# Prefix sums of a linear attention: two rounded passes over split key-value products

## Chip, cores and metric
One core of a Trainium2 chip. The metric is the time of one execution in microseconds of device time, lower is better. Engines are called by their names: TensorE (PE in the rows), VectorE (DVE), ScalarE (ACT), GpSimd (POOL), and SyncE (SP), which only issues transfers.

## What is computed
2048 tokens (2 sequences of 1024) of 128 channels go through a layer with a linear attention and a small mixture of 4 experts, then through a layer that sends each token to 2 of 8 experts. The change lies in the attention:

```python
kv = k_phi[..., :, None] * v[..., None, :]     # 16 heads of 8 x 8
kv_prefix = jnp.cumsum(kv, axis=1)             # along the tokens
k_prefix = jnp.cumsum(k_phi, axis=1)
num = jnp.einsum('bthd,bthdm->bthm', q_phi, kv_prefix)
denom = jnp.sum(q_phi * k_prefix, axis=-1, keepdims=True)
attn = num / (denom + 1e-06)
```

## The kernel before, in words
The tokens stand in 16 tiles of 128, four tiles to a block; eight tiles are one sequence. The first layer runs as a software pipeline of 23 steps s = 0 to 22, written out by hand once for each engine. Step s works on attention tile s (for s below 16), on the projections of the next block, on the layer norms of the block before, and from s = 7 on also on one pair of block and expert of the small mixture (`ups`, `silus`, `downs`). With b, f = divmod(s, 4), f says what else a step holds. Each engine executes its own list strictly in order; semaphores tie the lists together.

The path of a tile t through the engines:
- VectorE, `outer(t)` (L833): 128x1152 products of keys and values into `kv[:, t % 2]`, 1024 columns for the numerator and 128 for the denominator. It is issued in step t-1, ahead of `attend(t-1)`, except in steps with f = 3 from s = 7 on, where it comes behind it.
- TensorE, `prefix(t)` (L1266 to L1282): the triangle `tri` times the 1024 columns of `kv`, as two fp32 products of 512 columns into two PSUM banks, then three narrow products (the state of the keys and values, the query times the state, the triangle times the last 128 columns). The query's product waits for ScalarE's `qT_evac(t)`.
- VectorE, `attend(t)` (L835): multiplies the two banks by the query (L842), sums (L854), divides (L862 to L868). The banks are free for the next tile when L842 is done.
- TensorE transposes the result (`att_transpose`, last in its step), ScalarE copies it out (`attT_evac`, among the last of its step).

`warm`, `transposes`, `mix_logits` and the like fill TensorE's list around this. In steps with f = 0 the stretch ahead of `prefix` holds the 16 products of `downs`; in the others `downs` comes behind `prefix`.

GpSimd's list in a step holds, in this order: `rotate_sum` (f = 3), `inv_std(1, b-1)` and `inv_std(0, b+2)` (f = 2), `residual3` (f = 0), `inv_std(2, b-3)` (f = 1), `difference` (f = 3), then `split(s)`, then `scatters` (f = 2). `inv_std(1, b-1)` makes the factors with which ScalarE's `xhat2(b-1)` normalises the block before (L462, output `xm`); in steps with f = 2 from s = 10 on `xhat2` stands ahead of `silus(0)` and `qT_evac` in ScalarE's list.

`high_part(k)` on ScalarE (L473, last in its step) and `split(k)` on GpSimd (L381) cut the up-projection weights of both mixtures into a rounded high part and a low part, in steps 0 to 7, so that these products run as three rounded passes (`fp32r`) in place of fp32. The weights of the second mixture go to `wuh` and `wul`.

Of the kernel before, what the change touches and what calls it, by code (L numbers as in the profile page):

```python
# [32 lines left out]
P = 128  # L33
# [33 lines left out]
def block_kernel(nc, x, small, proj, wmod, w1, w2, b2, w_up, w_down, const, cmask, out):  # L67
    with ExitStack() as ctx:
# [46 lines left out]
        kv = sb("kv", [P, 2, CH])  # L115
        qp = sb("qp", [P, CH])
# [21 lines left out]
        zero = wuh[:, 0:2, :].bitcast(F32).rearrange("p e f -> p (e f)")  # L138
# [23 lines left out]
        second = sb("second", [P, E2, BT])  # L162
        trash = sb("trash", [P, E2, BT])
        addr = sb("addr", [P, 4, BT])
        in_first = sb("in_first", [P, E2, BT])
        row_w = sb("row_w", [P, E2, BT])
        back_i = sb("back_i", [P, E2, BT], U32)

        back = wide[:, 0:TILES * 2 * D].rearrange("p (k t d) -> p k t d", t=TILES, k=2)

# [3 lines left out]
        def rows(e):  # L174
# [20 lines left out]
        kv_ready, cum_ps, tail_ps, qT_ps, qT_ready, cum_read, tail_read, state_ready, att_ready, attT_ps, attT_ready = (  # L195
            sem(n) for n in ("kv_ready", "cum_ps", "tail_ps", "qT_ps", "qT_ready", "cum_read", "tail_read",
# [150 lines left out]
        def _(pool):  # L347
# [57 lines left out]

            def scatter(k, t):
                g.indirect_dma_start(out=(line1, line2)[k],  # L407
                                     out_offset=bass.IndirectOffsetOnAxis(dest_i[:, t, k:k + 1], 0),
                                     in_=h3r[:, t, :], in_offset=None).then_inc(scattered[k], 16)
# [8 lines left out]
            inv_std(0, 1)  # L418
            for s in range(STEPS):
                b, f = divmod(s, BT)  # L420
                if f == 3 and b >= 2 and live(b + 1):
                    rotate_sum(b + 1)
                if f == 2 and live(b - 1):
                    inv_std(1, b - 1)
                if f == 2 and b < 2:
                    rotate_sum(b + 1)
                if f == 0 and live(b - 3):
                    residual3(b - 3)
                if f == 1 and live(b - 3):
                    inv_std(2, b - 3)  # L430
                if f == 2 and live(b + 2):
                    inv_std(0, b + 2)
                if f == 3 and live(b):
                    difference(b)
                if s < 2 * E1:
                    split(s)
                if f == 2 and live(b - 4):
                    scatters(b - 4)
# [13 lines left out]
        def _(act):  # L452
# [20 lines left out]
            def high_part(k):  # L473

                act.wait_ge(wst_in[k // E1], 16)
                if k == E1:
                    act.wait_ge(zeroed, 16 * (E2 + BT))
# [42 lines left out]
            def phi_exp(blk):  # L520
                act.wait_ge(rot_ready, blk + 1)
                if blk >= 1:
                    act.wait_ge(phi_ready, blk)
                a_.activation(rot_b[:], phi[:, blk % 2], ACT.Exp)
                a_.activation(qk[:], phi[:, blk % 2], ACT.Relu).then_inc(exp_ready, 1)

# [48 lines left out]
            def silu(u):  # L575

                e = u // FC
                act.wait_ge(up_ps, u + 1)
                if e >= 2:
# [14 lines left out]

            xhat(0)
# [13 lines left out]
            a_.activation(qk[:, 1:], phi[:, 0, 1:], ACT.Relu).then_inc(exp_ready, 1)  # L609
            for s in range(STEPS):  # L610
# [67 lines left out]
                if s < 2 * E1:  # L678
                    high_part(s)
            route_exps(LAST - 1)  # L680
# [16 lines left out]
        def _(dve):  # L697
# [360 lines left out]
            def slot_kinds():  # L1058

                slot = c_sb[:, None, C_SLOT:C_SLOT + BT].broadcast_to([P, E2, BT])  # L1060
                step(v.tensor_tensor(second[:], slot, count[:, :, None].broadcast_to([P, E2, BT]), ALU.is_ge))
                after()
                step(v.scalar_tensor_tensor(trash[:], second[:], -float(TOKENS),
# [146 lines left out]
        def _(pe):  # L1210
# [55 lines left out]
            def prefix(t):  # L1266
# [3 lines left out]
                pe.wait_ge(kv_ready, t + 1)  # L1270
                claim(B_KV, cum_read, t + 1)
                claim(B_KV + 1, cum_read, t + 1)
                mm(ps[:, B_KV, :], tri, kv_[:, 0:512])
                mm(ps[:, B_KV + 1, :], tri, kv_[:, 512:1024]).then_inc(cum_ps, 1)
# [301 lines left out]
```

## Time and profile before

| what | value |
|---|---|
| time, median of 3 runs | 367.1 us (366.33 to 368.52) |
| the profiled execution's own time | 368.22 us |
| its span, first to last instruction | 366.4 us |
| TensorE busy | 277.0 us (76%) |
| VectorE busy | 242.5 us (66%) |
| ScalarE busy | 148.3 us (40%) |
| GpSimd busy | 120.8 us (33%) |
| mean granted TensorE clock | 0.879 of full |

Busy shares are means over stages with different limits; the rows further down go by stage. The clock is given as a share of TensorE's full speed: 1.00 is 2.4 GHz, 0.5 is 1.2 GHz. "Idle before" an instruction is the time in which its engine had nothing running, with the instruction that ended the wait. Steps 0 to 6 run from about 20 to 84 us of the span, steps 7 to 15 from about 84 to 195, steps 16 to 22 to about 246; then come routing, the second mixture and the store.

### The profile page before, as it was taken

What the parts mean: (1) busy time and instruction counts of PE and PEld (TensorE: products, weight loads), DVE (VectorE), ACT (ScalarE), POOL (GpSimd) and SP (SyncE); (2) the same over time, 40 slices, a digit from 0 to 9 for tenths busy, and PEclk for the clock granted to TensorE, in tenths of its full rate; (3) what the DMA queues carried; (4) which work ended last, traced back from release to release, by engine and by line L of the source; (5) the groups of instructions that cost most, each with busy time, mean ns of one, the idle gap of its engine ahead of it and who ended that gap; (6) DMA issues with size and microseconds to landing.
All of it is one profiled execution on the core that took longest, in us unless ns stands there. A gap on an engine that the chain in (4) does not pass through costs nothing.

```text
span 366.4 us, 4940 instructions
## 1 busy us (share of the span) xinstructions
PE 277.0 (76%) x1586; PEld 215.6 (59%) x1586; DVE 242.5 (66%) x735; ACT 148.3 (40%) x278; POOL 120.8 (33%) x145
## 2 busy tenths in 40 slices
PE   1767658758599899989999989999120699999910
PEld 1423324435477687658777878879020489999910
DVE  2469999977869986599758834956761244564315
ACT  3750442437825447243553665442020073453200
POOL 3101171155100202413002353317456604664740
PEclk9986965985899999999999999999755579999975
DMA  7993003000020000000000000001012454221128
GB/s 239 404 386 163 1 1 116 0 0 0 17 100 0 2 0 3 2 2 0 0 2 1 2 29 31 1 3 60 15 44 63 143 177 118 67 72 37 52 83 296
DMA packets 15241, 25.02 MB, mean 68 GB/s; under 512 B 2032, under 2 KB 10352, under 8 KB 14448
## 3 DMA queue, kind: packets, MB, share of 16 engines
q1 hardware_dynamic: 12592, 19.41, 15.9%
q0 software_dynamic: 2048, 4.25, 3.5%
q10 hardware_dynamic: 576, 1.05, 0.8%
q8 instruction: 13, 0.21, 0.2%
q14 instruction: 12, 0.10, 0.1%
HBM read 15.16 MB, written 11.68 MB: 73 GB/s over the span
## 4 chain that ended last, share of the span: by engine, by line
PE 49%; DVE 26%; issue 7%; ACT 6%; DMA 5%; POOL 4%; SPq 1%; POOLq 0%; DVEq 0%; ACTq 0%
PE ps L1222 45%; DVE nd L854 3%; DVE qp L842 3%; DVE kv L833 2%; PE ps L1243 2%; POOL line L407 2%; DVE acc L931 2%; DMA wide<-chosen 1%; DMA wmod_sb<-in_wmod 1%; ACT hid L582 1%; DMA phi<-line 1%; DVE st L719 1%; PE ps L1486 1%; DVE rden L862 1%; POOL rstd L373 1%
## 5 line engine op out<-in xcount | busy, mean ns | idle before, releaser
L1222 PE MATMUL ps<-w_sb,hid 128*128 128x128 f32 x512 | 59.9, 276 | 0.7 <-DVE acc L931 0.7
L1222 PEld LDWEIGHTS ps<-w_sb,hid 128*128 128x128 f32 x512 | 58.8, 192 | 1.8 <-DVE acc L931 0.9
L582 ACT ACTIVATE hid<-ps,s_sb 128x512 f32<-128x512 f32 x64 | 43.2, 686 | 27.7 <-PE ps L1222 27.1
L1222 PE MATMUL ps<-kv,c_sb 128*128 128x512 f32 (+1 forms) x96 | 43.4, 566 | 5.3 <-DVE qp L842 4.3
L407 POOL DMA_INDIRECT line<-h3r,dest_i x32 | 31.3, 978 | 23.4 <-DVE dest_i L1049 14.7
L1222 PE MATMUL ps<-h2h,w1h 128*128 128x512 f32 x80 | 37.0, 463 | 0.5 <-ACT hid L582 0.3
L1222 PE MATMUL ps<-h2l,w1h 128*128 128x512 f32 x80 | 32.5, 406 | 0.0
L1222 PE MATMUL ps<-h2h,w1l 128*128 128x512 f32 x80 | 32.3, 404 | 0.0
L1222 PEld LDWEIGHTS ps<-wd_sb,hid 128*128 128x128 f32 x256 | 29.7, 192 | 0.9 <-ACT hid L274 0.2
L1222 PE MATMUL ps<-wd_sb,hid 128*128 128x128 f32 x256 | 30.0, 275 | 0.0
L1222 PEld LDWEIGHTS ps<-kv,c_sb 128*128 128x128 f32 x96 | 18.6, 215 | 18.8 <-issue 17.1
L842 DVE TENSOR_TENSOR qp<-ps,phi 128x1024 f32<-128x1024 f32 x16 | 19.5, 1220 | 14.6 <-PE ps L1222 14.5
L369 POOL TENSOR_SCALAR ve<-mv 128x4 f32<-128x4 f32 x12 | 2.9, 246 | 67.3 <-DVE mv L722 67.1
L274 ACT ACTIVATE hid<-ps 128x512 f32<-128x512 f32 x32 | 19.2, 599 | 11.2 <-PE ps L1222 8.5
L931 DVE SCALAR_TENSOR_TENSOR acc<-ps,gwp,acc 128x128 f32<-128x128 f32 x64 | 18.0, 344 | 8.5 <-PE ps L1222 8.2
L447 POOL DMA_INDIRECT chosen<-xh,back_i x16 | 15.4, 961 | 22.0 <-DVE xh L1195 18.3
L833 DVE TENSOR_TENSOR kv<-phi,vx 128x1152 f32<-128x1152 f32 x16 | 21.7, 1354 | 0.3
L854 DVE TENSOR_REDUCE nd<-qp 128x144 f32<-128x1152 f32 x16 | 21.5, 1345 | 0.1
L690 ACT ACTIVATE h2h<-ps 128x512 fp32r<-128x512 f32 x8 | 4.8, 598 | 39.2 <-PE ps L1486 39.2
L385 POOL TENSOR_TENSOR w1l<-wst,w1h 128x512 fp32r<-128x512 f32 x8 | 10.1, 1282 | 28.9 <-ACT w1h L480 28.8
L1222 PEld LDWEIGHTS ps<-h2h,w1h 128*128 128x128 f32 x80 | 15.7, 196 | 5.6 <-issue 3.3
L447 POOL DMA_INDIRECT chosen<-xm,back_i x16 | 15.3, 958 | 10.1 <-DVE xm L1195 6.5
(202 smaller groups left out, 534.8 us busy)
## 6 DMA issues: line engine op xcount, KB each, us to landing
line<-wuh SPq DMA_DIRECT2D x8, 262.0 KB, 12.8
line<-line SPq DMA_DIRECT2D x8, 262.0 KB, 3.3
phi<-line SPq DMA_DIRECT2D x8, 262.0 KB, 3.0
wd_sb<-in_w_down SPq DMA_DIRECT2D x1, 2048.0 KB, 12.2
chosen<-wuh SPq DMA_DIRECT2D x4, 512.0 KB, 11.4
wst<-in_w_up SPq DMA_DIRECT2D x2, 1024.0 KB, 5.5
x_sb<-in_x SPq DMA_DIRECT2D x4, 256.0 KB, 6.6
wst<-in_w SPq DMA_DIRECT2D x1, 1024.0 KB, 7.9
```

The source lines that it names most:

```text
L274: nc.scalar.activation(hid[:, e % 2, c, :], ps[:, 2 + c, :], ACT.Gelu).then_inc(ehid_ready, 1)
L385: g.tensor_tensor(lo, wst[:, k % E1, :], hi.bitcast(F32), ALU.subtract).then_inc(w_split, 1)
L407: g.indirect_dma_start(out=(line1, line2)[k], out_offset=bass.IndirectOffsetOnAxis(dest_i[:, t, k:k + 1], 0), in_=h3r[:, t, :], in_offset= ...
L447: g.indirect_dma_start(out=chosen, out_offset=bass.IndirectOffsetOnAxis(back_i[:, e, j:j + 1], 0), in_=xstage(e)[:, j, :], in_offset=None) ...
L582: a_.activation(hid[:, e % 2, u % FC, :], ps[:, B_UP[u % 2], :], ACT.Silu, bias=s_sb[:, c:c + 1]).then_inc(hid_ready, 1)
L690: a_.activation(h2h[:, e % 2, :], ps[:, e % 2, :], ACT.Copy).then_inc(rowsT_hi, 1)
L833: v.tensor_tensor(o_, k_, v_, ALU.mult).then_inc(kv_ready, 1)
L842: v.tensor_tensor(qp[:, 0:DH * D].rearrange("p (m c) -> p m c", m=DH), ps[:, B_KV:B_KV + 2, :].rearrange("p b (m c) -> p (b m) c", m=4), q ...
L854: a = step(v.tensor_reduce(nd[:, 0, :], qp[:].rearrange("p (c d) -> p c d", d=DH), AX.X, ALU.add))
L931: last = v.scalar_tensor_tensor(acc[:, j, :], ps[:, mix_bank(e), j * D:(j + 1) * D], gwp[:, e // E1 % 2, c:c + 1], acc[:, j, :], ALU.mult, ...
L1222: return m.matmul(o, l, r, start=start, stop=stop)
L1243: last = m.transpose(ps[:, bank, j * P:(j + 1) * P], src[:, j], ident)
```

## The change
ScalarE writes a copy of the 1024 columns of `kv`, rounded to `fp32r` (`kv_high_part`), GpSimd the difference of `kv` and that copy (`kv_low_part`), and TensorE multiplies a rounded triangle by both, two passes for each bank. The last 128 columns stay as they were. The two parts lie in `wul` and `wuh`, so the second mixture's weights are split in steps 16 to 19 in place of 4 to 7, the zeros come from `hid`, and four small tensors of the second mixture lie in `acc`.

```diff
+        tri_r = sb("tri_r", [P, P], F32R)
+        kv_hi, kv_lo = (w[:].rearrange("p e f -> p (e f)").rearrange("p (i n) -> p i n", i=2) for w in (wul, wuh))
-        zero = wuh[:, 0:2, :].bitcast(F32).rearrange("p e f -> p (e f)")
+        zero = hid[:, 0, 0:2, :].rearrange("p e f -> p (e f)")
...
+            def kv_low_part(t):
+                pool.wait_ge(kv_high, t + 1)
+                kv_ = kv[:, t % 2, 0:DH * D]
+                g.tensor_tensor(kv_lo[:, t % 2, :], kv_, kv_hi[:, t % 2, :].bitcast(F32), ALU.subtract) \
+                    .then_inc(kv_low, 1)
...
             inv_std(0, 1)
+            kv_low_part(0)
             for s in range(STEPS):
...
                 if f == 3 and live(b):
                     difference(b)
-                if s < 2 * E1:
+                if s + 1 < TILES:
+                    kv_low_part(s + 1)
+                if s < E1:
                     split(s)
+                if TILES <= s < TILES + E1:
+                    split(s - TILES + E1)
                 if f == 2 and live(b - 4):
                     scatters(b - 4)
...
                 if k == E1:
-                    act.wait_ge(zeroed, 16 * (E2 + BT))
+                    act.wait_ge(tail_ps, TILES)
...
+            def kv_high_part(t):
+                act.wait_ge(kv_ready, t + 1)
+                a_.activation(kv_hi[:, t % 2, :], kv[:, t % 2, 0:DH * D], ACT.Copy).then_inc(kv_high, 1)
...
                 act.wait_ge(up_ps, u + 1)
+                if u == 0:
+                    act.wait_ge(zeroed, 16 * (E2 + BT))
...
+            a_.activation(tri_r[:], tri, ACT.Copy).then_inc(tri_ready, 1)
             xhat(0)
...
             a_.activation(qk[:, 1:], phi[:, 0, 1:], ACT.Relu).then_inc(exp_ready, 1)
+            kv_high_part(0)
             for s in range(STEPS):
...
                     if live(b + 2):
                         xhat(b + 2)
-                if s < 2 * E1:
+                if s + 1 < TILES:
+                    kv_high_part(s + 1)
+                if s < E1:
                     high_part(s)
+                if TILES <= s < TILES + E1:
+                    high_part(s - TILES + E1)
...
-                pe.wait_ge(kv_ready, t + 1)
+                if t == 0:
+                    pe.wait_ge(tri_ready, 1)
                 claim(B_KV, cum_read, t + 1)
                 claim(B_KV + 1, cum_read, t + 1)
-                mm(ps[:, B_KV, :], tri, kv_[:, 0:512])
-                mm(ps[:, B_KV + 1, :], tri, kv_[:, 512:1024]).then_inc(cum_ps, 1)
+                pe.wait_ge(kv_low, t + 1)
+                for i in range(2):
+                    n = slice(i * 512, (i + 1) * 512)
+                    mm(ps[:, B_KV + i, :], tri_r[:], kv_hi[:, t % 2, n], stop=False)
+                    last = mm(ps[:, B_KV + i, :], tri_r[:], kv_lo[:, t % 2, n], start=False)
+                last.then_inc(cum_ps, 1)
```

## Rows read from the trace of the kernel before

**Rows 1.** The page's chain that ended last, shares of the span by engine.

```profile
PE 49%; DVE 26%; issue 7%; ACT 6%; DMA 5%; POOL 4%; SPq 1%; POOLq 0%; DVEq 0%; ACTq 0%
```

**Rows 2.** Stretches: PE, PEld, DVE, ACT, POOL busy (instructions); clock, DMA share, GB/s.

```profile
28.00:62.00 34.00, 23.49 (x61) 12.16 (x61) 33.20 (x56) 10.50 (x27) 11.33 (x10) 0.71 0.19 69
...
97.00:130.00 33.00, 31.12 (x158) 23.07 (x159) 26.12 (x60) 15.04 (x34) 3.28 (x5) 0.95 0.10 33
```

**Rows 3.** Timeline of PE, steps 8 and 9: start us, us, what.

```profile
110.01 0.40 PE L1222 MATMUL ps<-h2l,w1h 128*128 128x512 f32 x1
110.24 0.39 PE L1222 MATMUL ps<-h2h,w1l 128*128 128x512 f32 x1
...
113.74 1.88 PE L1222 MATMUL ps<-kv,c_sb 128*128 128x512 f32 x4
115.46 0.41 PE L1222 MATMUL ps<-vx,phi 128*128 128x144 f32 x2
```

**Rows 4.** Timeline of PE behind an idle stretch, end of step 7.

```profile
97.31 1.11 PE L1243 MATMUL ps<-c_sb,xh 128*128 128x128 f32 x4 [4.02 <-ACT xh L462]
...
98.65 0.63 PE L1222 MATMUL ps<-h2l,w1h 128*128 128x512 f32 x1
99.07 0.63 PE L1222 MATMUL ps<-h2h,w1l 128*128 128x512 f32 x1
...
100.35 0.45 PE L1222 MATMUL ps<-h2h,w1l 128*128 128x512 f32 x1
```

**Rows 5.** Groups by form: busy us, mean ns, idle before.

```profile
L385 POOL TENSOR_TENSOR w1l<-wst,w1h 128x512 fp32r<-128x512 f32 x8 | 10.1, 1282 | 28.9 <-ACT w1h L480 28.8
...
L525 ACT ACTIVATE qk<-phi 128x1024 f32<-128x1024 f32 x3 | 3.1, 1042 | 0.0
```

**Rows 6.** Timeline of POOL, a two-input operation of 1024 columns.

```profile
80.62 2.34 POOL L404 TENSOR_TENSOR phi<-phi,rot_b 128x1024 f32<-128x1024 f32 x1 [1.16 <-DVE rot_b L791]
```

**Rows 7.** Timeline of ACT, last instructions of step 8.

```profile
109.97 1.39 ACT L582 ACTIVATE hid<-ps,s_sb 128x512 f32<-128x512 f32 x2
```

**Rows 8.** Timelines of ACT and PE, end of step 9 and step 10.

```profile
124.73 0.28 ACT L538 ACTIVATE attT<-ps 128x128 f32<-128x128 f32 x1 [0.48 <-PE ps L1287]
...
126.51 1.64 ACT L462 ACTIVATE xm<-x,shift,rstd 128x128 f32<-128x128 f32 x4
...
127.39 1.88 PE L1222 MATMUL ps<-kv,c_sb 128*128 128x512 f32 x4
...
129.53 0.51 PE L1222 MATMUL ps<-state,qT 128*128 128x144 f32 x2
```

**Rows 9.** Timelines of POOL, ACT and PE, end of step 13 and step 14.

```profile
170.51 0.23 POOL L369 TENSOR_SCALAR ve<-mv 128x4 f32<-128x4 f32 x1 [7.29 <-DVE mv L722]
...
172.42 0.26 POOL L378 TENSOR_TENSOR shift<-shift,rstd 128x4 f32<-128x4 f32 x1
...
170.84 0.28 ACT L538 ACTIVATE attT<-ps 128x128 f32<-128x128 f32 x1 [2.99 <-PE ps L1287]
172.78 1.65 ACT L462 ACTIVATE xm<-x,shift,rstd 128x128 f32<-128x128 f32 x4 [1.66 <-POOL shift L378]
...
176.27 0.51 PE L1222 MATMUL ps<-state,qT 128*128 128x144 f32 x2 [0.86 <-ACT qT L531]
```

**Rows 10.** Timelines of DVE and POOL, an overlap in step 1.

```profile
40.44 0.85 DVE L862 TENSOR_SCALAR rden<-nd 128x16 f32<-128x16 f32 x1
...
39.99 1.26 POOL L385 TENSOR_TENSOR w1l<-wst,w1h 128x512 fp32r<-128x512 f32 x1 [10.60 <-ACT w1h L480]
```

**Rows 11.** Timeline of DVE, products with the query of tiles 0 and 8.

```profile
31.14 1.21 DVE L842 TENSOR_TENSOR qp<-ps,phi 128x1024 f32<-128x1024 f32 x1
...
106.35 1.22 DVE L842 TENSOR_TENSOR qp<-ps,phi 128x1024 f32<-128x1024 f32 x1 [3.51 <-PE ps L1222]
```

**Rows 12.** Timelines of POOL and ACT, steps 17 and 18.

```profile
208.19 0.24 POOL L369 TENSOR_SCALAR ve<-mv 128x4 f32<-128x4 f32 x1 [1.70 <-DVE mv L722]
...
206.48 1.39 ACT L582 ACTIVATE hid<-ps,s_sb 128x512 f32<-128x512 f32 x2
210.46 0.88 ACT L462 ACTIVATE xm<-x,shift,rstd 128x128 f32<-128x128 f32 x2 [2.59 <-POOL shift L378]
```

**Rows 13.** DMA issues: KB each, us to landing.

```profile
wst<-in_w_up SPq DMA_DIRECT2D x2, 1024.0 KB, 5.5
```

More of the change, by code:

```diff
@@ L161, in block_kernel @@
         count_i = sb("count_i", [P, E2], U32)
-        second = sb("second", [P, E2, BT])
-        trash = sb("trash", [P, E2, BT])
         addr = sb("addr", [P, 4, BT])
-        in_first = sb("in_first", [P, E2, BT])
-        row_w = sb("row_w", [P, E2, BT])
         back_i = sb("back_i", [P, E2, BT], U32)
         back = wide[:, 0:TILES * 2 * D].rearrange("p (k t d) -> p k t d", t=TILES, k=2)
+        second, trash, in_first, row_w = (
+            acc[:, 0, i * E2 * BT:(i + 1) * E2 * BT].rearrange("p (e t) -> p e t", e=E2) for i in range(4))
         def gate_rows(e):
@@ L194, in block_kernel @@
             sem(n) for n in ("qkv_ps", "qkv_ready", "rot_parts", "rot_ready", "exp_ready", "phi_ready"))
-        kv_ready, cum_ps, tail_ps, qT_ps, qT_ready, cum_read, tail_read, state_ready, att_ready, attT_ps, attT_ready = (
-            sem(n) for n in ("kv_ready", "cum_ps", "tail_ps", "qT_ps", "qT_ready", "cum_read", "tail_read",
+        kv_ready, kv_high, kv_low, tri_ready, cum_ps, tail_ps, qT_ps, qT_ready, cum_read, tail_read, state_ready, att_ready, attT_ps, attT_ready = (
+            sem(n) for n in ("kv_ready", "kv_high", "kv_low", "tri_ready", "cum_ps", "tail_ps", "qT_ps", "qT_ready", "cum_read", "tail_read",
                              "state_ready", "att_ready", "attT_ps", "attT_ready"))
@@ L1060, in slot_kinds @@
                 slot = c_sb[:, None, C_SLOT:C_SLOT + BT].broadcast_to([P, E2, BT])
-                step(v.tensor_tensor(second[:], slot, count[:, :, None].broadcast_to([P, E2, BT]), ALU.is_ge))
+                step(v.tensor_tensor(second, slot, count[:, :, None].broadcast_to([P, E2, BT]), ALU.is_ge))
                 after()
-                step(v.scalar_tensor_tensor(trash[:], second[:], -float(TOKENS),
+                step(v.scalar_tensor_tensor(trash, second, -float(TOKENS),
                                             c_sb[:, C_TRASH:].rearrange("p (e t) -> p e t", e=E2), ALU.mult, ALU.add))
```

## The prediction, made before the changed kernel was run
> **What bounds the kernel now.** I read the chain that ended last first: TensorE holds half of it, VectorE a quarter [rows 1]. That mixes stages, so the table by stretches comes next. Around tiles 0 to 3 VectorE is busy for 33.2 of 34.0 us, TensorE for 23.5 at a granted clock of 0.71; in steps 8 to 10 TensorE is busy for 31.1 of 33.0 us at 0.95 and VectorE for 26.1 [rows 2]. So the attention has two halves: up to tile 7 VectorE sets the pace, from tile 8 TensorE does. A cheaper TensorE product can pay in the second half only. GpSimd looks free in both, but what counts is when it starts and what it holds, which the timelines show.
>
> **What TensorE gives back.** The wide products of tile 9 take from 113.74 to 115.46, 1.72 us, as four records of 0.43; rounded products of the same width start 0.23 apart [rows 3]. Four of them are 0.93 us: 0.79 us less for each tile at the full clock (2.4 GHz). For tiles 8 to 15 that is 8 x 0.79 = **6.3 us at most**. Tiles 0 to 7 save more each at 1.2 GHz, on an engine that isn't the bound there: nothing.
>
> **What it adds.** Per tile one ScalarE copy of 1024 columns, 1.04 us by the nearest form [rows 5], and behind it one GpSimd subtraction of 1024 columns. For that I take 2.35: a two-input operation of that size took 2.34 [rows 6], and twice the 512-column subtraction with the same rounded output is 2.56 [rows 5]. With the semaphores, some 3.5 us lie between the moment ScalarE reaches the copy and TensorE's start. The copy stands last in ScalarE's step, so this moment isn't when `kv` is ready but when ScalarE's step is done.
>
> *Tiles 9 to 15, the wait for the low part.* Step 8 ends on ScalarE with two evacuations at 111.36 [rows 7]; plus 3.5 the low part is there at 114.9, and TensorE asks at 113.74 [rows 3]: 1.1 us of wait against 0.79 saved. For tile 10 the copy starts at 125.01, the low part is there at 128.5, TensorE asks at 127.39 [rows 8]: 1.1 again. Tiles 11, 13 and 15 repeat this with about 0.9 each. Tiles 8 and 12 have the 16 `downs` products ahead of the prefix, which cover it; they keep their 0.79. Tiles 8, 9, 11, 12, 13, 15 together: -1.6 + 0.5 = **-1.1 us**. If the cover of tiles 8 and 12 failed, they would cost what tile 9 does.
>
> *Steps 10 and 14, GpSimd's queue.* Here is the largest single cost. The low part of the tile stands on GpSimd ahead of `inv_std(1)` of the next step, and it waits for ScalarE's end of step, while the statistics that `inv_std(1)` needs are long there. In step 14: `inv_std(1)` now runs from 170.51 to 172.68 and `xm` follows at 172.78 [rows 9]. Afterwards the copy starts at 171.12 (behind the evacuation at 170.84), the low part ends at 174.6, `inv_std(1)` at about 176.6, `xm` starts near 176.7: 4 us later. Behind `xm` on ScalarE stand two `silu`, `h3T` and `qT`, and TensorE's query-times-state product waits for `qT`; it started at 176.27 after a wait for just that [rows 9]. So TensorE is late by about 4. Step 10 is the same: `xm` at 126.51, afterwards near 130.5; the waiting product at 129.53 [rows 8] comes at 133.6. **+8.2 us** for both, with the two tiles' savings and waits inside. Bounds: zero, if other work of ScalarE is what `qT` already waited for; 5 each, if the lock below stretches the low part.
>
> *Tiles 0 to 8, where VectorE sets the pace.* From tile 0's query product to tile 8's are 75.2 us [rows 11]. GpSimd's instructions and some of VectorE's exclude each other: a 16-element operation lasted 0.85 us, from 40.44 to 41.29, while a GpSimd subtraction ran from 39.99 to 41.25 [rows 10]: it ended when that did. Now such a subtraction takes 2.35, falls in every tile into the end of `attend`, where L862 and L868 are of this kind, and in steps 0 to 3 `split` follows at once. Going through the lists by hand: tile 0 is 1.0 later, since the first copy stands ahead of the evacuation that feeds the convolution; tiles 1 to 4 lose about 1.75 each; tiles 5 to 7, which are rid of their `split`, about 0.9 each; at tile 8, whose shorter product is counted above, 0.6 of a wait for TensorE that was there goes. 1.0 + 7.0 + 2.6 - 0.6 = **+10.0 us**. Bounds: zero, if the subtractions fall beside VectorE's PSUM reads and its idle time; 8 x 2.35 = 18.8, if VectorE stands still for each.
>
> The Trainium skill, "SBUF — State Buffer", section "Who interferes with whom", speaks against this change: a VectorE operation with two SBUF inputs, or in a two-port mode, and a GpSimd one that reads SBUF take one port pair in turn, whoever starts first keeping it to the end. The 0.85 us of [rows 10] agree. By the rule alone, without the lists, the cost lies anywhere up to the upper bound just given.
>
> *Steps 16 to 19, the moved splits.* `split(5)` now stands ahead of `inv_std(1, 3)`, which ran at 208.19 [rows 12]. The two evacuations at 206.48 end at 207.87 [rows 12]; copy (about half of 1.04, plus start) and 1.28 [rows 5] end it near 209.8, so `xm`, at 210.46, and TensorE behind it come about 1.4 late. The scatters of step 18 move back by some 6 us behind `split(6)`; the next user of GpSimd is a residual that has slack. **+1.5 us**, bounds 0 and 4. The second half of the weights is loaded near step 19 in place of step 8, 5.5 us [rows 13] during which nobody asks for it: SyncE's next wait is for the routing counts, far behind. The zeros from `hid`, the four small tensors in `acc` and the rounded triangle (one 128-column copy while TensorE waits for its first weights) cost nothing: their cover is idle time at the start and at the end of the first layer, and uncovered each is a copy of under 0.3 us by its share of [rows 5].
>
> **Sum:** -1.1 + 8.2 + 10.0 + 1.5 = +18.6 us on the profiled execution's 368.2 (span 366.4 and 1.8 around it): 386.8. The median of the runs is 1.1 below that execution, so the forecast is rounded to **386 us**.
>
> **Rivals.**
> 1. *Covered, faster.* The parts are ready before TensorE asks, because `kv` is made a step ahead. Then the 6.3 us arrive: 367.1 - 6.3 = 361, 362 to 365 with some waits. For it: ScalarE and GpSimd are idle in most of steps 8 to 10 [rows 2]. Against it: the copy's place at the end of ScalarE's list. It decides at one point, whether the low part of tile t+1 ends before the `ups` of step t+1 do; by [rows 3, 7] it doesn't, by 1.1 us. 9%.
> 2. *Milder.* VectorE's locks in the first half fall mostly beside what doesn't need the port, a third of the 10.0, and half of the queue cost of steps 10 and 14 is covered: -1.1 + 4.1 + 3.3 + 1.5 = +7.8, so 375, and 371 to 380 around it. For it: a chain of small waits is easily counted twice. 20%.
> 3. *The clock as well.* Behind 4.02 us without work TensorE ran at the lower level, 1.2 GHz: starts 0.42 apart at 98.65 and 99.07, until 100.35 [rows 4], in place of 0.23. The gaps in steps 10 and 14 are as long, and the waits in the first half grow. 3 us at half speed cost 1.5; with two such gaps and more of the first half at the lower level, +3 to +6: 389 to 392. 18%. The Trainium skill, "TensorE: Matmul & The Clock Gate", section "HAM oscillation — how this bites in real kernels", says that idle gaps bring the clock down; [rows 4] agree for this kernel, and by it this rival would be the forecast.
> 4. *No shorter product.* If the rounded passes with this triangle take 0.43 each, TensorE gains nothing and 6 us more are lost: 392. Against it: [rows 3]. 3%.
> 5. *A wash*, gains and waits cancelling: 5%.
>
> The forecast itself, 380 to 389, has 45%.
>
> **How the numbers follow.** Slower by over 0.5% (about what a measurement of this kernel can tell from no change, by the spread of the three runs): the forecast, rivals 2, 3 and 4, 86%; within: 5%; faster: 9%. The range goes from 371, the low end of rival 2, to 393, beyond rival 3; rivals 1 and 5 stay outside.
>
> **What would show it.** Right, step by step: the four wide products of a tile about 0.93 us at the full clock; a wait of about 1 us ahead of them for GpSimd in tiles 9, 11, 13, 15 and none in 8 and 12; query-times-state waiting some 4 us for `qT` in steps 10 and 14; VectorE's L862 and L868 stretched to the end of a GpSimd subtraction in tiles 1 to 7, and tile 8's query product some 9 to 10 us later than at 106.35; the second mixture unchanged in length. Wrong: low parts that are ready before TensorE asks, `xm` in steps 10 and 14 no later relative to its step, L862 and L868 at their old lengths.

## The result: 393.3 us, 7.3% slower, and the profile after

The changed kernel takes **393.3 us** (median of four runs, 391.76 to 397.27), the kernel before 366.72 beside it: a ratio of 1.073, 95% interval 1.064 to 1.082. The forecast was 386.0, so the direction is right, and the time lies 7.3 us above the forecast and 0.3 above the end of its range. The profiled execution took 392.49 us with a span of 390.7, which is 24.3 more than the span before.

The page's chain that ended last, by engine, of the changed kernel (it answers to [rows 1]):

```profile
PE 40%; DVE 18%; POOL 13%; issue 12%; ACT 10%; DMA 5%; SPq 1%; POOLq 0%; DVEq 0%; ACTq 0%
```

GpSimd's share has gone from 4 to 13%, TensorE's from 49 to 40%: the chain now runs through the engine that looked free. The page's groups of the changed kernel show what does it (columns as in [rows 5]):

```profile
L411 POOL TENSOR_TENSOR wuh<-kv,wul 128x1024 fp32r<-128x1024 f32 x16 | 38.0, 2376 | 121.7 <-ACT wul L543 121.7
...
L1248 PE MATMUL ps<-wul,tri_r 128*128 128x512 f32 x32 | 16.5, 515 | 32.3 <-POOL wuh L411 32.3
...
L859 DVE TENSOR_TENSOR kv<-phi,vx 128x1152 f32<-128x1152 f32 x16 | 26.7, 1670 | 0.3
...
L543 ACT ACTIVATE wul<-kv 128x1024 fp32r<-128x1024 f32 x16 | 16.9, 1055 | 8.5 <-DVE kv L859 8.5
```

The low part takes 2.38 us (2.35 was taken), the copy 1.06 (1.04 was taken). TensorE was idle for 32.3 us ahead of the first rounded products, in the end always for GpSimd. VectorE's `outer` has grown from 1354 ns in the kernel before to 1670.

Where the 24.3 us arise is read from VectorE's products with the query, which come once in every tile. In the changed kernel, tiles 0, 8, 10, 11, 14 and 15 (tiles 0 and 8 answer to [rows 11]):

```profile
31.29 1.22 DVE L868 TENSOR_TENSOR qp<-ps,phi 128x1024 f32<-128x1024 f32 x1
...
115.39 1.23 DVE L868 TENSOR_TENSOR qp<-ps,phi 128x1024 f32<-128x1024 f32 x1 [0.81 <-PE ps L1248]
...
139.23 1.22 DVE L868 TENSOR_TENSOR qp<-ps,phi 128x1024 f32<-128x1024 f32 x1
...
157.11 1.22 DVE L868 TENSOR_TENSOR qp<-ps,phi 128x1024 f32<-128x1024 f32 x1 [2.95 <-PE ps L1248]
...
192.00 1.23 DVE L868 TENSOR_TENSOR qp<-ps,phi 128x1024 f32<-128x1024 f32 x1
...
211.91 1.22 DVE L868 TENSOR_TENSOR qp<-ps,phi 128x1024 f32<-128x1024 f32 x1 [2.97 <-PE ps L1248]
```

The same rows of the kernel before, tiles 10, 11, 14 and 15:

```profile
129.31 1.23 DVE L842 TENSOR_TENSOR qp<-ps,phi 128x1024 f32<-128x1024 f32 x1 [1.01 <-PE ps L1222]
140.63 1.23 DVE L842 TENSOR_TENSOR qp<-ps,phi 128x1024 f32<-128x1024 f32 x1 [2.59 <-PE ps L1222]
...
175.21 1.23 DVE L842 TENSOR_TENSOR qp<-ps,phi 128x1024 f32<-128x1024 f32 x1
188.27 1.23 DVE L842 TENSOR_TENSOR qp<-ps,phi 128x1024 f32<-128x1024 f32 x1 [2.77 <-PE ps L1222]
```

| from | before | after | longer by | forecast |
|---|---|---|---|---|
| start to tile 8 | 106.35 | 115.39 | 9.04 | 9.2 |
| tile 8 to tile 10 | 22.96 | 23.84 | 0.88 | 0.3 |
| tile 10 to tile 11 | 11.32 | 17.88 | **6.56** | 4.2 |
| tile 11 to tile 14 | 34.58 | 34.89 | 0.31 | -0.7 |
| tile 14 to tile 15 | 13.06 | 19.91 | **6.85** | 4.2 |
| tile 15 to the end of the span | 178.13 | 178.79 | 0.66 | 1.5 |
| sum | 366.4 | 390.7 | 24.3 | 18.7 |

(The last column is the forecast's terms put into these stages: 10.0 less tile 8's 0.79 is 9.2; the waits less 0.79 give 0.3 for tile 9 and 0.1 each for 11, 13 and 15; its own sum rounds to 18.6. The waits of tiles 10 and 14 stand inside the forecast's 4.1 each, but were measured in the stages ahead.) Of the 5.6 us between the two sums, 5.0 lie in two stages, and those are steps 10 and 14.

**First half, the lock.** Timelines of VectorE, then GpSimd, in steps 1 and 2 of the changed kernel:

```profile
42.42 0.85 DVE L745 BATCH_NORM_STATS2 st<-x_sb 128x6 f32<-128x128 f32 x4
...
43.60 2.17 DVE L815 TENSOR_TENSOR phi<-qk,c_sb 128x1024 f32<-128x1024 f32 x1
45.69 2.29 DVE L817 TENSOR_TENSOR rot_b<-qk,c_sb 128x1024 f32<-128x1024 f32 x1
...
53.77 2.27 DVE L894 TENSOR_TENSOR att<-nd,rden 128x128 f32<-128x128 f32 x1
...
42.26 2.43 POOL L411 TENSOR_TENSOR wuh<-kv,wul 128x1024 fp32r<-128x1024 f32 x1 [6.12 <-ACT wul L543]
44.65 2.26 POOL L386 TENSOR_TENSOR w1l<-wst,w1h 128x512 fp32r<-128x512 f32 x1
...
53.46 2.33 POOL L411 TENSOR_TENSOR wuh<-kv,wul 128x1024 fp32r<-128x1024 f32 x1
```

Here the two engines take turns (the "lock" of the prediction: while one of them runs such an operation, the other's lasts until it ends). L815 starts 1.09 us ahead of the end of the low part and lasts 2.17; `split` behind the low part waits for L815 and lasts 2.26 in place of 1.28; L817 waits for `split` and lasts 2.29. The division's L894, 0.39 us where it is left alone (at 42.19), lasts 2.27 from 53.77 to 56.04, over the end of the low part at 55.79. L745 has one input and runs beside the low part at its 0.85.

The two operations that the forecast named carry little of it. L888 and L894 (L862 and L868 before the change) are stretched in tiles 0, 2 and 3 alone; in tiles 1, 4, 5, 6 and 7 they last 0.17 and 0.39 to 0.40. Some of these operations were stretched before the change too, so that the two together add 2.0 us in tiles 0 to 7. Up to tile 8's query product all of VectorE's operations add 8.0, most of it in others: L815 and L817 above, or in tile 4 an operation of 512 columns (L912) that lasts 2.10 in place of 0.69. VectorE's idle time adds 1.0, and in that is a wait which isn't the lock. In step 6 `inv_std(1, 0)` stands behind the low part as in steps 10 and 14: its statistics are there at 83.45, it starts at 85.54, when the low part is done, and VectorE, waiting for ScalarE's `h2h` behind it, is idle for 5.85 us in place of 3.28. Ahead of tile 8's product VectorE is idle for less (0.81 in place of 3.51). Timelines of VectorE, tile 4 and step 6 of the changed kernel, then step 6 of the kernel before:

```profile
72.79 0.39 DVE L894 TENSOR_TENSOR att<-nd,rden 128x128 f32<-128x128 f32 x1
...
73.73 2.10 DVE L912 SCALAR_TENSOR_TENSOR attT<-attT,wide 128x512 f32<-128x512 f32 x1
...
93.52 0.69 DVE L924 TENSOR_TENSOR h2l<-h2T,h2h 128x512 fp32r<-128x512 f32 x1 [5.85 <-ACT h2h L581]
```

```profile
83.82 0.69 DVE L898 TENSOR_TENSOR h2l<-h2T,h2h 128x512 fp32r<-128x512 f32 x1 [3.28 <-ACT h2h L563]
```

**Steps 10 and 14, the queue.** What TensorE waited for from 105 to 215 us, the longest row of its waits in the changed kernel (us in total, times, longest):

```profile
PE ps L1248 <- ACT qT L549: 9.6, 2, 5.0
```

Timelines of the changed kernel in step 10, GpSimd, VectorE, ScalarE and TensorE (they answer to [rows 8]):

```profile
135.51 2.37 POOL L411 TENSOR_TENSOR wuh<-kv,wul 128x1024 fp32r<-128x1024 f32 x1 [11.72 <-ACT wul L543]
137.96 1.22 POOL L370 TENSOR_SCALAR ve<-mv 128x4 f32<-128x4 f32 x1
...
136.20 2.89 DVE L859 TENSOR_TENSOR kv<-phi,vx 128x1152 f32<-128x1152 f32 x1
...
140.98 1.65 ACT L475 ACTIVATE xm<-x,shift,rstd 128x128 f32<-128x128 f32 x4 [4.88 <-POOL shift L379]
...
138.02 0.48 PE L1248 MATMUL ps<-wul,tri_r 128*128 128x512 f32 x1 [0.99 <-POOL wuh L411]
...
139.03 0.41 PE L1248 MATMUL ps<-vx,phi 128*128 128x144 f32 x2
143.98 0.85 PE L1248 MATMUL ps<-state,qT 128*128 128x144 f32 x2 [4.55 <-ACT qT L549]
...
146.34 0.63 PE L1248 MATMUL ps<-h2l,w1h 128*128 128x512 f32 x1
146.76 0.63 PE L1248 MATMUL ps<-h2h,w1l 128*128 128x512 f32 x1
...
148.22 2.06 PE L1248 MATMUL ps<-w_sb,hid 128*128 128x128 f32 x17
```

Step 14 repeats it, GpSimd and TensorE (they answer to [rows 9]):

```profile
190.63 1.33 POOL L370 TENSOR_SCALAR ve<-mv 128x4 f32<-128x4 f32 x1
...
197.24 0.85 PE L1248 MATMUL ps<-state,qT 128*128 128x144 f32 x2 [5.03 <-ACT qT L549]
```

Busy times by stretch of the changed kernel; the first two answer to [rows 2], with the same columns, the last two lie behind the waits for `qT`:

```profile
28.00:62.00 34.00, 18.39 (x59) 13.19 (x59) 33.38 (x48) 12.30 (x27) 19.68 (x13) 0.69 0.10 40
106.00:140.00 34.00, 28.82 (x154) 22.51 (x154) 29.36 (x61) 15.11 (x31) 8.99 (x6) 0.95 0.01 1
...
144.00:148.00 4.00, 4.00 (x14) 3.58 (x15) 2.56 (x7) 1.82 (x3) 0.00 (x0) 0.51 0.00 0
...
197.30:202.80 5.50, 5.50 (x21) 4.92 (x22) 3.73 (x9) 2.67 (x4) 0.00 (x0) 0.53 0.00 0
```

VectorE is as full in the first half as before (33.4 of 34.0 us), but does less: 48 instructions in place of 56. Around steps 8 to 10 TensorE, busy for 31.1 of 33.0 us before, now stands idle for 5 of 34.0.

In step 10 the four wide products go from 138.02 to 139.03, 1.01 us in place of 1.72 [rows 3], behind 0.99 of wait: what tile 10 gains, it has waited for. Then the queue: low part, `inv_std(1)`, `xm` at 140.98, `qT`, and TensorE idle for 4.55 us. Two things are to be seen that the sum didn't hold. `outer` starts during the low part and lasts 2.89; GpSimd's next operation, on 4 columns, falls behind it and lasts 1.22 (0.23 in [rows 9]). And TensorE comes back at half speed: products start 0.42 apart, at a granted clock of 0.51 from 144 to 148 and of 0.53 in step 14.

### The profile page after: what moved, and what is told of

Read it like the earlier page. It is cut to its first block, busy times and chain, and to the rows that moved or that the text cites. A ratio compares the mean times of both kernels' runs of the same rounds, so it can differ in the third digit from the quotient of the medians.

```text
span 390.7 us, 4975 instructions
## 1 busy us (share of the span) xinstructions
PE 270.9 (69%) x1586; PEld 222.7 (57%) x1586; DVE 257.8 (66%) x735; ACT 162.7 (42%) x295; POOL 163.1 (42%) x161
## 4 chain that ended last, share of the span: by engine, by line
PE 40%; DVE 18%; POOL 13%; issue 12%; ACT 10%; DMA 5%; SPq 1%; POOLq 0%; DVEq 0%; ACTq 0%
PE ps L1248 36%; POOL wuh L411 6%; ACT wul L543 2%; DVE kv L859 2%; POOL line L415 2%; POOL rstd L374 2%; DVE acc L957 2%; PE ps L1269 1%; DMA wide<-chosen 1%; ACT hid L602 1%; POOL ve L370 1%; DMA wmod_sb<-in_wmod 1%; DVE nd L880 1%; DMA phi<-line 1%; DVE ohb L1007 1%
## 5 line engine op out<-in xcount | busy, mean ns | idle before, releaser
L411 POOL TENSOR_TENSOR wuh<-kv,wul 128x1024 fp32r<-128x1024 f32 x16 | 38.0, 2376 | 121.7 <-ACT wul L543 121.7
L415 POOL DMA_INDIRECT line<-h3r,dest_i x32 | 31.3, 977 | 19.6 <-DVE dest_i L1075 10.7
L1248 PE MATMUL ps<-h2h,w1h 128*128 128x512 f32 x80 | 38.5, 482 | 0.5 <-ACT hid L602 0.3
L1248 PE MATMUL ps<-wul,tri_r 128*128 128x512 f32 x32 | 16.5, 515 | 32.3 <-POOL wuh L411 32.3
L1248 PE MATMUL ps<-h2l,w1h 128*128 128x512 f32 x80 | 33.6, 420 | 0.0
L1248 PE MATMUL ps<-h2h,w1l 128*128 128x512 f32 x80 | 33.3, 416 | 0.0
L1248 PEld LDWEIGHTS ps<-wul,tri_r 128*128 128x128 f32 x32 | 7.1, 222 | 38.8 <-issue 37.8
L859 DVE TENSOR_TENSOR kv<-phi,vx 128x1152 f32<-128x1152 f32 x16 | 26.7, 1670 | 0.3
L868 DVE TENSOR_TENSOR qp<-ps,phi 128x1024 f32<-128x1024 f32 x16 | 19.5, 1220 | 8.8 <-PE ps L1248 8.4
L543 ACT ACTIVATE wul<-kv 128x1024 fp32r<-128x1024 f32 x16 | 16.9, 1055 | 8.5 <-DVE kv L859 8.5
L1248 PEld LDWEIGHTS ps<-h2h,w1h 128*128 128x128 f32 x80 | 16.5, 207 | 5.8 <-issue 3.3
```

What stands on the lines that cost most here:

```text
L411: g.tensor_tensor(kv_lo[:, t % 2, :], kv_, kv_hi[:, t % 2, :].bitcast(F32), ALU.subtract) \
L415: g.indirect_dma_start(out=(line1, line2)[k], out_offset=bass.IndirectOffsetOnAxis(dest_i[:, t, k:k + 1], 0), in_=h3r[:, t, :], in_offset= ...
L543: a_.activation(kv_hi[:, t % 2, :], kv[:, t % 2, 0:DH * D], ACT.Copy).then_inc(kv_high, 1)
L859: v.tensor_tensor(o_, k_, v_, ALU.mult).then_inc(kv_ready, 1)
L868: v.tensor_tensor(qp[:, 0:DH * D].rearrange("p (m c) -> p m c", m=DH), ps[:, B_KV:B_KV + 2, :].rearrange("p b (m c) -> p (b m) c", m=4), q ...
L1248: return m.matmul(o, l, r, start=start, stop=stop)
```

## Experiments

### Which half costs what

*First half alone.* The parts and the rounded passes in tiles 0 to 7, fp32 in tiles 8 to 15.

```diff
-                if s + 1 < TILES:
+                if s + 1 < TPB:
                     kv_low_part(s + 1)
...
+                if t < TPB:
+                    pe.wait_ge(kv_low, t + 1)
...
+                else:
+                    pe.wait_ge(kv_ready, t + 1)
+                    mm(ps[:, B_KV, :], tri, kv_[:, 0:512])
+                    mm(ps[:, B_KV + 1, :], tri, kv_[:, 512:1024]).then_inc(cum_ps, 1)
```

> The changed kernel with the two rounded passes and their parts in tiles 0 to 7 alone; tiles 8 to 15 are multiplied in fp32 as before (the counterpart of the kernel with the passes in tiles 8 to 15 alone). Theory (the cost of the first half, 9 to 10 us at tile 8's query product, and the cost of steps 8 to 15 are two separate terms that add up): tile 8's query product at 115 to 117, from there to tile 15's 81 to 83 us as in the kernel before (81.92), so 374 to 378, 2 to 3% slower than the kernel before. Rival (the delay of the first half is taken up again behind tile 8, where TensorE's waits in steps 8 to 10 leave room, and the whole of the change's cost lies in the second half): 372 or less.

Measured: 379.54 us, ratio 1.034 [1.028, 1.040]. VectorE's query products of tiles 8 and 15 in this kernel:

```profile
116.83 1.22 DVE L868 TENSOR_TENSOR qp<-ps,phi 128x1024 f32<-128x1024 f32 x1 [3.59 <-PE ps L1248]
...
198.73 1.22 DVE L868 TENSOR_TENSOR qp<-ps,phi 128x1024 f32<-128x1024 f32 x1 [2.77 <-PE ps L1248]
```

From tile 8 to tile 15 it takes 81.90 us, as the kernel before (188.27 - 106.35 = 81.92). The delay of the first half is carried to the end and not taken up again. The time is 1.5 us above the theory's range, though tile 8 (10.5 us late) and the stretch behind it lie within theirs; the profiled execution took 378.76.

*Second half alone.* The counterpart, `TPB <= s + 1 < TILES` in place of `s + 1 < TPB`.

> Two rounded passes for tiles 8 to 15 alone, tiles 0 to 7 as before the change (no copy, no subtraction); all positions as in the changed kernel. Theory (the loss has two parts, about 9 us up to tile 8 from GpSimd's subtractions against VectorE, and about 15 us from steps 10 and 14): the first part goes, 382 to 386, qp of tile 8 at 105 to 106. Rival (the second part grows out of the first): 375 or less, or 390 and more.

Measured: 382.43 us, ratio 1.044 [1.040, 1.048]. Tile 8 at 103.25, tile 15 at 199.63: 96.4 us for steps 8 to 15, as in the changed kernel (211.91 - 115.39 = 96.5). The two halves cost 12.4 and 15.9 us above their kernels before. Together that is 28, near the 26.6 of the whole change: two terms that add up. Tile 8 comes some 2 us ahead of the 105 to 106 expected; the run with late splits, below, takes that up.

### Which part of the work costs it

*Parts made, products as before.* TensorE multiplies `kv` in fp32 and waits for `kv_ready` alone; the parts are made and read by nobody. VectorE's `outer` waits for the low part of two tiles before, whose `kv` it overwrites.

```diff
+                    dve.wait_ge(kv_low, t - 1)
...
-                pe.wait_ge(kv_low, t + 1)
...
+                pe.wait_ge(kv_ready, t + 1)
+                mm(ps[:, B_KV, :], tri, kv_[:, 0:512])
+                mm(ps[:, B_KV + 1, :], tri, kv_[:, 512:1024]).then_inc(cum_ps, 1)
```

> ScalarE and GpSimd make the two parts as in the changed kernel, but TensorE multiplies kv by the fp32 triangle as before the change and waits only for kv; VectorE's products wait for the low part two tiles back before they overwrite its source. Theory (what costs is the work on ScalarE and GpSimd: the shared access with VectorE and the queue ahead of inv_std; TensorE's waits of about 1 us and its savings of 0.79 us nearly cancel): 390 to 395, qp of tile 8 near 115, the gaps of steps 10 and 14 still there. Rival (TensorE's wait for the low part, 32 us in the waits of the changed kernel, sets the loss): 375 or less, qp of tile 8 near 107.

Measured: 391.25 us, ratio 1.066 [1.063, 1.068]; tile 8 at 115.98. Here TensorE neither waits for the parts nor gains from shorter products, and the kernel is as slow as the changed one. So TensorE's waits, net of what its shorter products give back, aren't what costs the time; that the parts are made where they are does. VectorE's added wait for the low part was never the last to end in this trace.

*No low part.* GpSimd makes none; TensorE waits for the copy and multiplies the high part twice, so the low part is left out of the sums.

```diff
-            kv_low_part(0)
...
-                pe.wait_ge(kv_low, t + 1)
+                pe.wait_ge(kv_high, t + 1)
...
-                    last = mm(ps[:, B_KV + i, :], tri_r[:], kv_lo[:, t % 2, n], start=False)
+                    last = mm(ps[:, B_KV + i, :], tri_r[:], kv_hi[:, t % 2, n], start=False)
```

> Leaves out the low part: GpSimd makes none, TensorE multiplies the high part twice and waits for ScalarE alone; all else as in the changed kernel. So the products are of the same number and width, but the prefix sums are of the high part doubled. Theory: without the GpSimd subtraction there is neither queue nor shared access; TensorE gets its 6.3 us in steps 8 to 15, the first copy costs 1.0, the moved splits 0.7: 360 to 363, faster than the kernel before. Rival (the copy at the end of ScalarE's step is enough to delay TensorE): 367 or more.

Measured: 363.87 us, ratio 0.991 [0.988, 0.994], so 29 us below the changed kernel and 0.9 above the theory's range. From tile 8 to tile 15 it takes 78.73 us, 3.2 less than before: half of the 6.3 that the shorter products could give. The copies, the four passes and the moved splits are all still in it. The whole of the loss, and more, hangs on GpSimd's subtraction; of the two parts, the copy isn't what costs it.

### Steps 10 and 14: queue and clock

*Norm first.* `inv_std(1, b-1)` moves from the steps with f = 2 to the end of the step before, ahead of the low part.

```diff
-                if f == 2 and live(b - 1):
-                    inv_std(1, b - 1)
...
+                if f == 1 and live(b - 1):
+                    inv_std(1, b - 1)
```

> The changed kernel with one move on GpSimd: the factors of the second layer norm, inv_std(1, b-1), stand in the step with f = 1, ahead of that step's low part, and no longer in the step with f = 2 behind it. Theory (GpSimd's queue in steps 10 and 14, with the clock that falls in the gaps it makes, holds over half of the loss): xm starts within 1 us of where it would without the low part, the query-times-state product no longer waits 4.5 and 5.0 us, no half-clock stretch behind it; 393 falls by 12 to 14 us to about 380. Rival (the wait for the low part itself delays TensorE and the gap only hides it): the gap shrinks but the prefix waits longer, 388 or more.

Measured: 384.05 us, ratio 1.043 [1.038, 1.049], 9.3 us below the changed kernel. From tile 10 to 11 it takes 11.26 us, as before the change (11.32): the queue is the cause in step 10, and all of the 6.56 goes with it, the clock too. Step 14 gave only a part. Timelines of this kernel there, GpSimd, VectorE and TensorE:

```profile
185.35 3.38 POOL L411 TENSOR_TENSOR wuh<-kv,wul 128x1024 fp32r<-128x1024 f32 x1 [1.20 <-ACT wul L543]
...
185.17 1.36 DVE L859 TENSOR_TENSOR kv<-phi,vx 128x1152 f32<-128x1152 f32 x1
...
188.87 0.47 PE L1248 MATMUL ps<-wul,tri_r 128*128 128x512 f32 x1 [2.92 <-POOL wuh L411]
```

Now `outer` starts 0.18 us ahead of the low part, keeps its 1.36, and the low part lasts 3.38. TensorE waits 2.92 us for it; tile 13 to 14 takes 13.91 us in place of 10.38 before the change and 11.35 behind it: the lock changed sides. In step 6 the same move made the low part the later one: TensorE waits 5.24 us for it, and tile 5 to 6 takes 19.24 us in place of 17.55. So 9.3 came where 12 to 14 were expected.

*The clock kept up.* 40 products that nobody reads fill TensorE's idle time ahead of the wait for `qT` in steps 10 and 14.

```diff
+                if t in (10, 14):
+                    for _ in range(40):
+                        mm(ps[:, B_M, 0:2 * P], ones, cm_sb[:].rearrange("p m n -> p (m n)"))
```

> The changed kernel with 40 products of 256 bf16 columns, without use, put on TensorE ahead of its wait for qT in steps 10 and 14. Theory (behind the two gaps TensorE runs at 1.2 GHz, which costs 1.8 and 2.5 us by the distance from that product to the next downs): the clock stays at 1.00 there, the two stretches last as before the change (2.4 and 3.2 us), the time falls by about 4 us to 389. Rival (the clock is not lost to the gaps, or its loss lies beside other waits): same time within 1.5 us.

Measured: 392.48 us, ratio 1.070 [1.067, 1.074], no gain to be seen against 393.3. So it was run again, next to the changed kernel itself.

> The changed kernel once more, unedited, on one chip beside the next one, since the first comparison of the two left 0.8 us of difference inside a spread of 4. Theory (the clock lost behind the two gaps costs about 4 us) and rival (it costs the time nothing): both 391 to 395 here; they part in the next kernel.

> The kernel with 40 unused products ahead of the wait for qT in steps 10 and 14, once more. Theory (the clock lost there is on the path): 3 to 4 us below the changed kernel beside it. Rival (what the clock gives back is lost to a later wait): within 1.5 us of it.

Measured: the changed kernel 391.89 us, 1.068 [1.064, 1.073]; the filled one 391.25 us, 1.067 [1.063, 1.070]. Timeline of TensorE in step 10 of the filled kernel, second run:

```profile
140.65 4.53 PE L1248 MATMUL ps<-cm_sb 128*128 128x256 bf16 x40
145.36 0.51 PE L1248 MATMUL ps<-state,qT 128*128 128x144 f32 x2 [0.18 <-ACT qT L549]
...
146.84 0.39 PE L1248 MATMUL ps<-h2h,w1l 128*128 128x512 f32 x1
147.07 0.40 PE L1248 MATMUL ps<-h2h,w1h 128*128 128x512 f32 x1
...
147.77 2.50 PE L1248 MATMUL ps<-w_sb,hid 128*128 128x128 f32 x21
```

With the gap filled the granted clock stays at 1.00, products start 0.23 apart, and `downs` begins 2.41 us behind the query's product, where the changed kernel needs 148.22 - 143.98 = 4.24 and the kernel before 2.40. In step 14 it is 3.21 in the first run and 3.11 in the second, in place of 5.67. So the half speed comes from the idle stretch, and it costs 1.8 and 2.5 us where it stands. In the stages of the table above, tile 10 to 11 takes 16.08 and 16.06 us in the two traces of the filled kernel (17.88 and 17.76 in the two of the changed one) and tile 14 to 15 takes 17.45 and 17.61 (19.91 and 19.80). Between tiles 11 and 14 the filled kernel loses 1.5 and 0.5 of this again; in its first trace TensorE drops to the lower level in step 13 as well (granted clock 0.69 from 178 to 183). From tile 8 to 15 the two filled kernels take 93.8 and 92.9 us, the changed one 96.5 and 96.3. For the whole time the rival holds: the medians differ by 0.6. A gain of 3 would hardly show beside what varies in any case, for the profiled executions of the changed first half (the same lists in five executions) reach tile 8 anywhere from 114.7 to 116.8 us. What the clock is worth at the end of the kernel stays open.

### Ways to keep the gain

*Copy made early.* Second half alone, with ScalarE's copy moved up behind `qT_evac` (f = 1, 2) or `gwT_evac` (f = 0), so that the low part doesn't wait for the end of ScalarE's step (with f = 3 it stays last).

```diff
                     if s < TILES:
                         qT_evac(s)
+                    if f in (1, 2) and TPB <= s + 1 < TILES:
+                        kv_high_part(s + 1)
...
```

> As the kernel with tiles 8 to 15 alone, and ScalarE's copy moved up in its step: behind qT in steps with f = 1 and 2, behind gwT with f = 0, last only with f = 3. Theory (what matters is where the parts stand in the queues): the low part is ready before TensorE asks, no queue ahead of inv_std, TensorE's 6.3 us arrive less some shared access and 0.7 for the moved splits: 360 to 364, faster than the kernel before. Rival (the GpSimd subtraction holds VectorE too long wherever it stands): 367 or more.

Measured: 369.13 us, ratio 1.007 [1.004, 1.009]. The theory expected 364 at most and missed; the rival holds. Steps 8 to 15 take 85.66 us, 10.7 less than with the late copy. TensorE's waits for the low part are gone from its longest waits, but it now waits for VectorE. Its two longest rows from 103 to 190 us in this kernel:

```profile
PE ps L1271 <- DVE h3r L983: 3.1, 1, 3.1
PE ps L1292 <- DVE acc L951: 2.2, 1, 2.2
```

Before the change these two took 0.5 and 0.9. Timelines of GpSimd and VectorE ahead of the longer one, step 13:

```profile
163.91 2.36 POOL L411 TENSOR_TENSOR wuh<-kv,wul 128x1024 fp32r<-128x1024 f32 x1 [2.86 <-ACT wul L542]
...
164.31 2.12 DVE L904 TENSOR_TENSOR state<-gtmp,state 128x144 f32<-128x144 f32 x1
```

An operation that lasted 0.31 us in the changed kernel (at 182.31) lasts 2.12 here, until the low part is done. Where the low part runs in VectorE's busy steps, it holds VectorE, and with it what TensorE waits for next.

*Low part on VectorE.* The same, with the subtraction on VectorE, 1.21 us: behind `attend` in steps with f = 0, later in the step with f = 1 and 2, and ahead of the next products for tiles 8 and 12.

```diff
-                if TPB <= s + 1 < TILES:
-                    kv_low_part(s + 1)
...
+                dve.wait_ge(kv_high, t + 1 - TPB)
+                v.tensor_tensor(kv_lo[:, t % 2, :], kv[:, t % 2, 0:DH * D], kv_hi[:, t % 2, :].bitcast(F32),
+                                ALU.subtract).then_inc(kv_low, 1)
...
```

> As the one with the copy moved up, and VectorE makes the low part in place of GpSimd, behind attend (f = 0), ln2 (f = 1) or split2 (f = 2), ahead of the next products with f = 0 for tiles 8 and 12. VectorE gets 8 subtractions of 1024 columns, about 1.2 us each by its other operations of that size. Theory (VectorE has time in steps 8 to 15, and without GpSimd no shared access): 359 to 363. Rival (VectorE's 10 us come onto the path): 366 or more.

Measured: 367.27 us, ratio 1.000 [0.995, 1.004]. Again no gain, and the theory's 363 missed: steps 8 to 15 take 81.90 us, where they took 81.92. TensorE waits 1.97 us for VectorE's `acc` in step 13, where it waited 0.88 before. Of the 6.3 us that TensorE gives back, 3.2 arrived without a low part; with one, made on either engine, none did. The profiled execution took 363.81, the shortest of the six, so that its trace doesn't stand for the median.

*Late splits alone.* The kernel before, with one part of the change: the second mixture's weights split in steps 16 to 19. The three kernels with parts in tiles 8 to 15 alone had all reached tile 8 some 3 us early, which pointed to this part as a gain.

```diff
-                if s < 2 * E1:
+                if s < E1:
                     split(s)
+                if TILES <= s < TILES + E1:
+                    split(s - TILES + E1)
...
```

> The kernel before with one part of the change alone: the second mixture's weights are split in steps 16 to 19 in place of 4 to 7; the products stay fp32 and there are no parts. Theory (in steps 4 to 7 the GpSimd subtraction of the split holds VectorE, which sets the pace there, and in steps 16 to 19 it holds little): tile 8's query product 103.3 to 103.6, as in the three half-way kernels, against 106.35; 0.7 to 1.5 us given back in steps 16 to 19; 364 to 366, 0.3 to 0.8% faster than the kernel before. Rival (the 3 us at tile 8 are taken up again by the waits of steps 8 to 15, or the late splits cost as much as they spare): 366.5 or more.

Measured: 367.87 us, ratio 1.001 [0.998, 1.004]. The rival holds. Tile 8's query product comes at 104.56, not at 103.3 to 103.6: 1.8 us ahead of the kernel before. About half of what the other three gain beyond that is tile 8's own shorter product (tile 7 to 8 takes 14.2 us there, 14.8 here). From tile 0 to tile 8 it is 1.1 us faster (74.09 against 75.21), and behind tile 15 it is 1.4 slower (179.51 against 178.13). The moved splits alone are worth nothing, and no version that was run beats the kernel before with the whole computation in it.

## Why the prediction was right, and where it was wrong

**What TensorE gives back: right.** Four wide products of tile 10 take 1.01 us, of tile 9 1.00 (0.93 forecast), and the full gain didn't arrive even without the low part (3.2 of 6.3).

**Tiles 9 to 15, the waits: right.** TensorE waited 1.00 in tile 9 (1.1 forecast), 0.74, 0.81 and 0.75 in 11, 13 and 15 (0.9 forecast), and not at all in 8 and 12, where `downs` covers it. The run with unused parts, without savings and without these waits, takes 95.95 us from tile 8 to 15 and the changed kernel 96.52: about nothing either way.

**Tiles 0 to 8, the lock: right in kind, in size partly by luck.** The sum is 9.04 us at tile 8 against 9.2. But the forecast put the low part into the end of `attend` in every tile, on L862 and L868, with 1.75 us for each of tiles 1 to 4. Their counterparts are stretched in tiles 0, 2 and 3 alone and add 2.0; in five of the eight tiles they aren't stretched, where the prediction had named "L862 and L868 at their old lengths" as a sign of being wrong. Tile 5's product is 6.5 late (8.0 forecast). The rest came from other operations that the lock caught and from 2.6 us of GpSimd's queue in step 6, where the forecast saw the queue in steps 10 and 14 only; a shorter wait ahead of tile 8 took some back. The runs with the same lists up to there came between 8.3 us late (the filled kernel's first run) and 10.5 (first half alone). The Trainium skill, "SBUF — State Buffer", section "Who interferes with whom", also says that a VectorE operation with at most one SBUF input, outside its two-port modes, doesn't contend. The trace agrees: L745, with one, ran at its 0.85 us beside the low part.

**Steps 16 to 22, the moved splits: right in size, partly by another path.** GpSimd's `split(5)`, `inv_std` and ScalarE's `xm` do follow each other, at 232.10, 233.33 and 235.43. Counted from tile 15's query product `xm` is 1.33 later (1.4 forecast), but TensorE only 0.46. Another 1.15 arises at the residual behind the scatters, to which the forecast gave slack. GpSimd's last `split` and the first operation of this residual run from 254.24 to 256.74, and an operation of 32 columns on VectorE, 0.19 us at 259.06, lasts until they are done. Timelines of VectorE and TensorE of the changed kernel, then TensorE of the kernel before:

```profile
253.96 2.83 DVE L1007 TENSOR_TENSOR ohb<-rt,rs 128x32 bf16<-128x32 f32 x1
...
272.81 0.95 PE L1248 MATMUL ps<-s_sb,h3T 128*128 128x8 f32 x8
```

```profile
247.56 0.95 PE L1222 MATMUL ps<-s_sb,h3T 128*128 128x8 f32 x8
```

These products, at the end of the first layer, come 60.90 us behind tile 15's query product (272.81 - 211.91) in place of 59.29, also in the kernel with late splits alone: 1.6 longer against 1.5 forecast. The 0.66 of the table is what was left at the end of the span. What lies between differs from execution to execution: with the same lists behind tile 15, four traces take 176.9 to 180.5 us from there to the end.

**Steps 10 and 14: the step that failed.** The forecast put 4.1 us on each, "with the two tiles' savings and waits inside", and it gave 5 as the upper bound. Measured were 6.56 and 6.85. Counted from the query product of its own tile, the state's product came 0.22 us behind it before the change in step 10 (129.53 - 129.31) and 4.75 after: 4.53 later. In step 14 it is 1.06 and 5.24: 4.18 later. So the queue itself was sized well, 8.7 against 8.2. The rest, 2.0 and 2.7, lies behind that product, and 1.8 and 2.5 of it are the products at half speed. The sum left the clock out: the prediction had seen it in [rows 4], priced it at 1.5 a gap and made it rival 3, with 18%. But the two gaps of 4 us were in the forecast's own sum, so the price of each belonged there too. With the gaps filled, 1.7 to 2.5 us of each of these two stages go. By the forecast's own price that makes 386.8 + 3.0 = 389.8, by the 4.3 measured 391.1, within 1.4 us of the profiled execution. The Trainium skill, "TensorE: Matmul & The Clock Gate", section "HAM oscillation — how this bites in real kernels", describes this, idle gaps that bring the clock down ahead of each new stretch of work; the 0.51 behind 4.55 us without work agrees. By that section rival 3 would have been the forecast, as the prediction noted. That the end of the kernel moves by the same 4.3 us isn't shown: filling the gaps gave the 4.3 back locally, some 3 by tile 15, and 0.6 in the medians. So the term of steps 10 and 14, 8.2 in the forecast's sum (8.4 with the waits of tiles 11 and 15) against 13.4 measured, was too small, and most of what it lacked is shown to be the clock, in its own stages. What the clock adds to the whole time stays open.

**The rivals.** Rival 1 (covered) is out: the low part was late by what was forecast, and where an early copy did cover it, VectorE paid. Rivals 2 and 5 gave less than was measured. Rival 4 is out: four rounded products took 1.01 us, not 1.72. Rival 3 named the mechanism, at 389 to 392.

## What to carry to other kernels

An operation moved to an engine that looks idle is priced by three things: what waits behind it in that engine's list, which operations of another engine it stretches while it runs, and what TensorE's clock does after the wait. Where a forecast contains an idle gap of TensorE for which the trace shows a slow restart elsewhere, the restart belongs in the sum, not among the rivals. And what it costs to make a part is best told from what it costs to wait for it by a run that makes the part and doesn't use it: here that run was as slow as the change.

## What the runs showed that was not expected

- The lock works against GpSimd too, and against its smallest operations: `inv_std`'s first, 4 columns wide, lasted 1.22 and 1.33 us behind `outer` in steps 10 and 14 (0.23 in [rows 9]), and a low part took 3.38 in place of 2.38. Long operations on both sides then take turns, so that a delay on one side is handed on.
- TensorE fell to the lower level behind shorter waits too: soon behind 2.92 us of wait (norm first, step 14) and behind 1.97 (low part on VectorE, step 13) products started 0.42 to 0.43 apart, and behind 2.20 (copy made early, step 13) all of them 0.23 apart. The filled kernel did so behind 0.81 (first run, step 13) and 1.53 (second run, step 14), where the changed kernel, behind the same waits, did not. The length of the one wait ahead didn't tell which.
- The time of the changed kernel varies more from run to run, 389.3 to 397.3 us over ten runs, than that of the kernel before, 364.2 to 369.8 over all of its sixty-one. In the traces steps 8 to 15 agree (96.5 and 96.3 us), while the way to tile 8 and the stretch behind tile 15 differ by 2 and 3.6 us between executions with the same lists there. Why wasn't found.
